# Gate transposes and b2 behind the first expert's hidden products, and the next norm's statistics behind the last expert's additions

## The diff under test

The gate's transposes and the b2 products move on TensorE from ahead of expert 0 to behind its hidden products; ScalarE computes the exponential, then the six gelus of expert 0, then the gate's copies. The hardware loops over experts become written-out ones, without the copy of b1. The pair differences move on VectorE from behind the b2 additions to behind expert 0's additions, and GpSimd's sum over them moves from `node_products` into `mixture`. Behind each addition of the last expert VectorE runs the statistics of that block. In `node_products` each normalised block is announced by itself, the transposes wait for the blocks of their group alone, and the addition of the bias goes from VectorE to GpSimd.

```diff
@@ mixture, sync
-                with sp.Fori(0, EXPERTS // 2) as q:
...
+                for e in range(EXPERTS):
+                    if e >= 2:
+                        sp.wait_ge(expert_free, e - 1)
+                    sp.dma_start(w1[:, e % 2], weights(a["L0_ffn_W1"][e])).then_inc(expert_loaded[e % 2], 16)
+                    sp.dma_start(w2[:, e % 2], weights(a["L0_ffn_W2"][e])).then_inc(expert_loaded[e % 2], 16)
@@ mixture, tensor
+                def gate_and_b2():
+                    pe.wait_ge(gate_set, 1)
+                    for b in range(NB):
+                        if b >= 4:
+                            pe.wait_ge(gateT_set, b // 4)
+                        last = pe.transpose(tr_ps[(b // 4) % 2][0:EXPERTS, (b % 4) * NP:(b % 4 + 1) * NP],
+                                            gate[:, b, :], k.ident[0:NP, 0:NP])
+                        if b % 4 == 3 or b == NB - 1:
+                            last.then_inc(gate_turned, 1)
+                    pe.wait_ge(gateT_set, NCH)
+                    for b in range(NB):
+                        if b >= 3:
+                            pe.wait_ge(added, b - 2)
+                        pe.matmul(out_ps[b % 3][0:NP, :], gateT[:, b * NP:(b + 1) * NP], b2[:], start=True, stop=True
+                                  ).then_inc(out_ready, 1)
+
+                for e in range(EXPERTS):
+                    pe.wait_ge(expert_loaded[e % 2], 32 * (e // 2 + 1))
+                    for j in range(HID):
+                        hidden(e, e % 2, j)
+                    if e == 0:
+                        gate_and_b2()
+                    pe.wait_ge(hid_set, (e + 1) * HID)
+                    for b in range(NB):
+                        outward(e, e % 2, b)
+                    pe.wait_ge(out_ready, NB + (e + 1) * NB)
+                    pe.sem_inc(expert_free, 1)
@@ mixture, vector
+                for e in range(EXPERTS):
+                    for b in range(NB):
+                        vec.wait_ge(out_ready, NB + e * NB + b + 1)
+
+                        vec.wait_ge(added, e * NB + b + 1)
+                        vec.scalar_tensor_tensor(k.x[:, b, :], out_ps[b % 3][0:NP, :], gate[:, b, e:e + 1],
+                                                 k.x[:, b, :], ALU.mult, ALU.add).then_inc(added, 1)
+                        if e == EXPERTS - 1:
+                            vec.wait_ge(added, NB * (e + 1) + b + 1)
+                            vec.bn_stats(k.stats5[:, b, :], k.x[:, b, :]).then_inc(stats_set, 1)
+                    if e == 0:
...
@@ mixture
+            @block.gpsimd
+            def _(gp):
+                ch = Chain(gp, edges_steps)
+                gp.wait_ge(pairs_set, 2 * NB)
+                for d in range(1, NB):
+                    ch.step(gp.tensor_tensor(k.edges_of[:], k.pairs[:, 0, :] if d == 1 else k.edges_of[:],
+                                             k.pairs[:, d, :], ALU.add))
@@ node_products
                 def _(gp):
-
-                    ch = Chain(gp, pool_steps)
-                    ch.step(gp.tensor_tensor(edges_of[:], pairs[:, 0, :], pairs[:, 1, :], ALU.add))
-                    for d in range(2, NB):
-                        ch.step(gp.tensor_tensor(edges_of[:], edges_of[:], pairs[:, d, :], ALU.add))
+                    gp.wait_ge(loaded, 48)
+                    for b in range(NB):
+                        gp.wait_ge(xn_ready, b + 1)
+                        gp.tensor_tensor(k.x[:, b, :], k.x[:, b, :], bias[0:NP, :], ALU.add).then_inc(biased, 1)
...
-                    norm_rows(vec, ch, root_ready, root_done, k.x, k.xn, stats, mv, rstd, 1)
+                    for b in range(NB):
+                        ch.mark(vec.bn_aggr(mv[:, b, :], k.stats5[:, b, :]))
+                    ch.wait()
+                    ch.step(vec.tensor_scalar(rstd[:], mv[:, :, 1], LN_EPS, None, ALU.add))
+                    vec.sem_inc(root_ready, 1)
+                    vec.wait_ge(root_done, 1)
+                    ch.step(vec.reciprocal(rstd[:], rstd[:]))
+                    for b in range(NB):
+                        vec.tensor_scalar(k.xn[:, b, :], k.x[:, b, :], mv[:, b, 0:1], rstd[:, b:b + 1],
+                                          ALU.subtract, ALU.mult).then_inc(xn_ready, 1)
                     turned_out(vec, vec.tensor_copy, 0, tr_ps, xnT, free, ready)
...
-                    pe.wait_ge(steps, 3 * NB + 2)
-                    turn_rows(pe, tr_ps, k.xn, k.ident, free, ready)
+                    for n, (ci, kc) in enumerate(TURNS):
+                        b0, nb = COLS[ci]
+                        if kc == 0:
+                            pe.wait_ge(xn_ready, b0 + nb)
+                        if n >= 2:
+                            pe.wait_ge(free[n % 2], n // 2)
...
```

More of the change, by code:

```diff
@@ L1097 @@
 FC = FF // P
[L1100 to L1110, removed]
 def turned_out(engine, copy, parity, tr_ps, dst, free, ready):
@@ L1597, in mixture @@
         b1 = k.sbuf("moe_b1", [P, EXPERTS, FC], F32, c)
-        b1_now = k.sbuf("moe_b1_now", [P, 2, FC], F32, c)
         w1 = k.sbuf("moe_w1", [P, 2, KC, FF], F32, c)
@@ L1617, in mixture @@
         hid_ready, hid_set, out_ready, added = S("hid_ready"), S("hid_set"), S("out_ready"), S("added")
-        centred, b1_set = S("centred"), S("b1_set")
+        centred, stats_set, edges_steps = S("centred"), S("stats5_set"), S("edges_of_steps")
         pairs_loaded, pairs_set = S("pairs_loaded"), S("pairs_set")
-        ITEMS = [("hidden", j) for j in range(HID)] + [("out", b) for b in range(NB)]
         with nc.Block() as block:
@@ L1631, in _ @@
                 sp.dma_start(pair_sums[:].rearrange("p b n -> p (b n)"), k.pair_sums).then_inc(pairs_loaded, 16)
-                with sp.Fori(0, EXPERTS // 2) as q:
[L1633 to L1639, removed]
+                for e in range(EXPERTS):
[3 more added lines that the diff above has]
+                    sp.dma_start(w2[:, e % 2], weights(a["L0_ffn_W2"][e])).then_inc(expert_loaded[e % 2], 16)
             @block.tensor
             def _(pe):
-                pe.sem_inc(expert_free, 2)
                 pe.wait_ge(wo_loaded, 16)
@@ L1713, in _ @@
                 act.activation(gate[:], gate[:], ACT.Exp).then_inc(gate_exp, 1)
[L1714 to L1729, removed]
+                act.wait_ge(gate_loaded, 64)
+                for e in range(EXPERTS):
+                    for j in range(HID):
+                        ci, m = divmod(j, FC)
+                        b0, nb = COLS[ci]
+                        act.wait_ge(hid_ready, e * HID + j + 1)
+                        act.activation(hidT[:, e % 2, m, b0 * NP:(b0 + nb) * NP], mm_ps[j % 2][:, 0:nb * NP],
+                                       ACT.Gelu_apprx_tanh, bias=b1[:, e, m:m + 1]).then_inc(hid_set, 1)
+                    if e == 0:
+                        for n, (b0, nb) in enumerate(COLS):
+                            act.wait_ge(gate_turned, n + 1)
+                            act.activation(gateT[:, b0 * NP:(b0 + nb) * NP], tr_ps[n % 2][0:EXPERTS, 0:nb * NP],
+                                           ACT.Copy).then_inc(gateT_set, 1)
             @block.vector
@@ L1751, in _ @@
                     vec.tensor_tensor(k.x[:, b, :], k.x[:, b, :], out_ps[b % 3][0:NP, :], ALU.add).then_inc(added, 1)
[L1753 to L1767, removed]
+                for e in range(EXPERTS):
+                    for b in range(NB):
[6 more added lines that the diff above has]
+                            vec.bn_stats(k.stats5[:, b, :], k.x[:, b, :]).then_inc(stats_set, 1)
+                    if e == 0:
+                        vec.wait_ge(pairs_loaded, 16)
+                        for b in range(NB):
+                            vec.tensor_copy(k.pairs[:, b, 0:1], pair_sums[0:NP, b, 0:1]).then_inc(pairs_set, 1)
+                            vec.tensor_tensor(k.pairs[:, b, 1:NW], pair_sums[0:NP, b, 1:NW],
+                                              pair_sums[0:NP, b, 0:NW - 1], ALU.subtract).then_inc(pairs_set, 1)
@@ L1768, in _ @@
+                vec.wait_ge(stats_set, NB)
                 vec.wait_ge(added, NB * (EXPERTS + 1))
                 vec.wait_ge(pairs_set, 2 * NB)
+            @block.gpsimd
[5 more added lines that the diff above has]
+                                             k.pairs[:, d, :], ALU.add))
@@ L1782, in node_products @@
             bias = k.sbuf("gnn_bias", [P, D], F32, c1)
-            stats = k.sbuf("stats5", [NP, NB, 6], F32, c1)
             mv = k.sbuf("mv5", [NP, NB, 2], F32, c1)
@@ L1790, in node_products @@
             ready, free = S("tr_ready5"), [S("tr_free_v5"), S("tr_free_a5")]
-            pool_steps = S("pool_steps5")
+            xn_ready, biased = S("xn_ready5"), S("x_biased")
             beta_ready, beta_set, alpha_ready, alpha_in = S("beta_ready"), S("beta_set"), S("alpha_ready"), S("alpha_in")
@@ L1811, in _ @@
                     ch = Chain(vec, steps)
-                    norm_rows(vec, ch, root_ready, root_done, k.x, k.xn, stats, mv, rstd, 1)
```

(25 more changed lines are left out.)

## The program it belongs to

```python
# x: 1250 nodes x 512, after the first graph part
hx = _layernorm(x); ...                       # attention gives y = o @ Wo
gate = softmax(y @ gate_W + gate_b)           # 8 experts
hid  = gelu(einsum('bnd,edf->bnef', y, W1) + b1)      # 512 -> 256 per expert
eo   = einsum('bnef,efd->bned', hid, W2) + b2         # 256 -> 512
x    = x + einsum('bned,bne->bnd', eo, gate)
xn   = _layernorm(x)                          # second graph part
alpha, beta = xn @ wc, xn @ wn
gamma = segment_sum(beta[dst], src) / counts[:, None]
x = x + alpha + gamma + bias
```

## Baseline

| | |
|---|---|
| time, median of 3 runs | 3298.26 us (3297.33 to 3301.16) |
| the profiled execution's own time | 3301.52 us |
| its span in the profile | 3299.6 us |
| busy: TensorE, VectorE, ScalarE, GpSimd | 2894.1, 2112.1, 1847.6, 1404.2 us |
| hidden products of all experts (L1668), x384 | 139.1 us |
| outward products of all experts (L1676), x320 | 139.4 us |
| additions of the experts (L1766), x80 | 60.1 us, 751 ns each |
| pair differences (L1756), x10 | 14.3 us, 1455 ns each |
| products with wn and wc (L1844), x160 | 36.0 + 36.0 us |

### Its profile

How to read it: one execution, slowest core, us unless ns; L and a number is a source line. 1 busy time by engine, 2 the same in 40 slices (tenths; PEclk the granted TensorE clock), 3 DMA queues, 4 the chain that set the end, 5 groups by cost and what they waited for, 6 DMA issues and landing times. The chain is left out here.

```text
span 3299.6 us, 35879 instructions
## 1 busy us (share of the span) xinstructions
PE 2894.1 (88%) x8017; PEld 1240.3 (38%) x8017; DVE 2112.1 (64%) x3348; ACT 1847.6 (56%) x4926; POOL 1404.2 (43%) x1542
## 2 busy tenths in 40 slices
PE   3989887799998799999889999869999999996998
PEld 1333333233334333333333333434355554443443
DVE  7888873788985489888388898463555512225142
ACT  4666643899994799997589999423222311111001
POOL 5777760677772377775077777100111100002010
PEclk9999998999999899999999999989899979998995
DMA  6777760777772477775177777210101010000000
GB/s 200 210 210 211 210 174 23 224 207 206 210 210 79 161 205 210 210 207 166 38 241 204 211 210 208 84 45 0 29 16 21 11 65 26 25 25 29 6 22 10
DMA packets 153379, 417.41 MB, mean 127 GB/s; under 512 B 37975, under 2 KB 46634, under 8 KB 152879
## 3 DMA queue, kind: packets, MB, share of 16 engines
q0 software_dynamic: 109632, 358.78, 37.7%
q1 hardware_dynamic: 42210, 53.84, 5.2%
q10 hardware_dynamic: 1338, 2.62, 0.2%
HBM read 393.77 MB, written 16.75 MB: 124 GB/s over the span
## 5 line engine op out<-in xcount | busy, mean ns | idle before, releaser
L696 POOL DMA_INDIRECT gathered_rows<-node_table,src_i x1368 | 1295.3, 947 | 736.3 <-DMA node_table<-xe 305.1
L962 PE MATMUL sum_ps<-gathered_rows,one_hot_dst 128*128 128x512 f32 x2736 | 1334.4, 608 | 100.2 <-PE sum_ps L962 36.9
L725 DVE SCALAR_TENSOR_TENSOR gathered_rows<-we_ps,weight_neg,gathered_rows 128x512 f32<-128x512 f32 x1368 | 975.4, 746 | 170.7 <-DMA gathered_rows<-node_table,src_i 113.3
L962 PEld LDWEIGHTS sum_ps<-gathered_rows,one_hot_dst 128*128 128x128 f32 x2736 | 485.6, 190 | 607.2 <-issue 533.9
L870 ACT ACTIVATE hT<-iota_src_odd,pair_src_neg 128x1251 bf16<-128x1251 int16 x360 | 478.4, 1329 | 89.8 <-PE mm_ps L1070 89.3
L885 ACT ACTIVATE dst_distance<-iota_dst,dst_neg 128x128 f32<-128x128 f32 x1368 | 527.9, 386 | 0.0
L737 DVE TENSOR_TENSOR agg<-sum_ps,agg 125x512 f32 x684 | 468.3, 685 | 76.7 <-PEq L965 71.7
L893 ACT ACTIVATE one_hot_dst<-dst_distance 128x128 f32<-128x128 f32 x1368 | 406.1, 297 | 146.8 <-PE sum_ps L962 140.4
L1070 PE MATMUL mm_ps<-hT 128*128 128x417 bf16 x1080 | 250.6, 340 | 80.1 <-PE sum_ps L962 19.9
L1070 PEld LDWEIGHTS mm_ps<-hT 128*128 128x128 bf16 x1080 | 81.0, 96 | 399.2 <-issue 161.2
L1766 DVE SCALAR_TENSOR_TENSOR x_nodes<-out_ps,gate,x_nodes 125x512 f32<-125x512 f32 x80 | 60.1, 751 | 211.8 <-PE out_ps L1676 211.8
(11 more groups left out here) (316 smaller groups left out, 2593.0 us busy)
## 6 DMA issues: line engine op xcount, KB each, us to landing
gathered_rows<-node_table,src_i POOLq DMA_INDIRECT x1368, 3.7
node_table<-xe SPq DMA_DIRECT2D x40, 256.0 KB, 2.0
gine_w<-in_L_gnn_W SPq DMA_DIRECT2D x8, 1024.0 KB, 14.3
moe_w<-in_L_ffn_W SPq DMA_DIRECT2D x16, 512.0 KB, 4.4
pair_sums<-sums_of_pairs SPq DMA_DIRECT2D x1, 3127.5 KB, 10.8
pair_sums_in<-pair_sums SPq DMA_DIRECT2D x1, 3127.5 KB, 12.0
q_and_peak<-qT SPq DMA_DIRECT2D x8, 312.5 KB, 3.3
k_and_one<-kT SPq DMA_DIRECT2D x8, 312.5 KB, 4.4
```

The lines of the kernel that those rows point to most:

```text
L696: gp.indirect_dma_start(out=rowsb[:, s, :], out_offset=None, in_=k.node_table[:, :], in_offset=bass.IndirectOffsetOnAxis(ap=k.src_i[:, t:t ...
L725: vec.scalar_tensor_tensor(rowsb[:, s, :], we_ps[:], k.weight_neg[:, t:t + 1], rowsb[:, s, :], ALU.mult, ALU.max).then_inc(mixed, 1)
L962: pe.matmul(sum_ps[g % BANKS][:], hot[:, s, :], rowsb[:, s, :], start=(j == 0), stop=(j == TG - 1)).then_inc(slot_free, 1)
```

## Expected

TensorE was taken to set the pace in the experts, waiting at the gate and, longer, before the norm transposes. Terms 2 + 1.5 + 20 = 23.5 us off, 3298.3 to about 3274.5; range 3264 to 3284.

## On the chip

New time over old: 0.991, so faster.

The kernel takes 3269.45 us (median of 4 runs, 3265.45 to 3272.67) against 3298.66 us for the kernel before on the same chip: ratio 0.991, 95% interval 0.9893 to 0.9927. That is 29.2 us less. The profiled execution spans 3265.1 us against 3299.6, so 34.5 us lie between the two traces.

The account below looks back on a forecast made before the run.

Parts of the forecast that it names:

- main term: Norm stage behind the last expert, TensorE's second and larger wait of 28.4 us: net 20 us off.
- 22 off and 3 back: Norm stage: four normalised blocks some 6 us after the last expert, 22 us off; VectorE's ten blocks and weights return 3.
- late landing of the weights: Norm stage: the weights of 2 MB may land only near 3018, part of the about 3 us coming back.
- strongest case for a slower kernel: Expert additions: GpSimd stretches about ten to 2.76 us (+10 us) and the clock falls twice more: 3306; slower 0.02.
- the clock falling twice more, at 11 us each: Part of the slower case: two further clock falls add 22 us to 3274 + 10, giving 3306.
- the slow stretch moves along, not shrink: Gate and expert 0: slow clock set in during narrow gate products would only shift; new order gains about 2 us.
- 6.4 us of softmax, transposes and copies off and about 4.5 us back: Gate: 6.4 us hidden under hidden products; alternating transposes and copies cost about 3.5 us, the last b2 addition about 1.
- the b2 products' 0.87 us each: b2 matmuls against 0.44 for outward ones of the same width: slow clock had set in during the narrow gate products.
- Constant waits: Expert loops: constant waits instead of loop registers give about 1.5 us more.

## Afterwards

### Why the prediction was right, and where a step was wrong

The forecast was 3274.5 us, from 3264 to 3284, faster with a chance of 0.95; the kernel takes 3269.45 us (3298.3 less the forecast's 23.5 us is 3274.8, a slip that changes nothing). Direction, range and main term held; one step was wrong, and two gains, 1.9 and 4.8 us in the traces, were not foreseen. Another 1.2 us lie ahead of the gate products, in code that is unchanged; there the traces differ by up to 3.7 us from kernel to kernel and run to run.

**The main cause.** The time was won in the norm stage behind the last expert, because GpSimd's sum of the pair counts no longer runs beside VectorE's normalisation. With this sum alone moved in the kernel before, the ten normalisations took 4.65 us instead of 18.4 and the kernel 3286.4 us against 3300.9. With the sum alone put back in the changed kernel, they took 24.5 us and the kernel 3294.1 us. The stage, from the last outward product to the first product with wn, lasted 37.8 us before, 23.4 with the sum alone moved, 38.8 with everything but the sum's move, and 16.6 with all of it. The statistics behind the additions and the block-wise start are thus worth 6.9 us, but only once the sum is out of the way. Beside the sum the two engines kept step, one normalisation of 2.76 us on VectorE to one addition of 2.72 us on GpSimd. The Trainium skill, page "SBUF — State Buffer", section "Who interferes with whom", names two cases in which a VectorE operation waits for GpSimd: the fast mode that `tensor_scalar` can enter, and two inputs in SBUF beside a GpSimd operation that reads SBUF. The trace agrees for the first (a `tensor_scalar` of one block took 0.46 us alone and 2.76 beside the sum), and the one-input statistics, 6.03 us in both cases, agree with the page's other half.

**Twenty us from this stage, said as 22 off and 3 back.** Measured: 22.6 us less idle time ahead of the transposes (28.4 to 5.8), 1.3 us back between them and the product with wn (9.5 to 10.8 us), so 21.3. (The forecast's own terms give 19, not the 20 it went on with.) The late landing of the weights that was feared did not occur: bias and weights were there at 3003.9, 5.6 us ahead of their use. The strongest case for a slower kernel was that GpSimd's sum, now beside expert additions, would stretch those as well. It ran from 2761.9 to 2786.3, and all 80 additions took 750 to 752 ns; each has one input in PSUM, one block in SBUF and a factor. That case also had the clock falling twice more, at 11 us each; it fell once more.

**The wrong step: "the slow stretch moves along, not shrink", with a gain of 2 us for the new order.** The stretch from the gate products to expert 1 became 5.4 us shorter. Of these, 3.0 us are waits of TensorE between products (7.1 us before, 4.1 after). The forecast had 6.4 us of softmax, transposes and copies off and about 4.5 us back, which leaves 2; 4.1 us came back, and it had left out the 0.6 us wait for the last gelu ahead of the outward products. With the order alone put back, the waits were 7.1 us again and the stretch 74.5 us instead of 70.9.

The clock did not do what was said. It was at 0.50 in one piece of about 40 us before, and in two pieces of about 10 and 20 us after, with full clock between. The change puts wide hidden products of 128 rows right behind the narrow gate products, and the clock rose 3 us into them (5.9 us in one of five traces with this order). It fell again 1.8 us into the b2 products, which are 8 rows high. That all this cost about what an unchanged slow stretch would have cost is luck: hidden products 1.4 us and b2 products 1.7 us shorter, outward products 2.8 us longer, in all 54.4 us instead of 54.7. The reordering by itself won nearly nothing from the clock.

What the height does was tested. With the new order and the b2 products filled with zeros to 128 rows, they took 8.85 us instead of 15.73 in both traces, the clock did not fall again, the three groups of products took 44.8 and 46.2 us instead of 54.4, and expert 1 started after 61.2 and 62.9 us instead of 70.9. So the second fall needs the flat b2 products; the transposes and handoffs ahead of them, which were the same, did not bring it by themselves. The forecast had taken the b2 products' 0.87 us each for a mere consequence of the slow stretch that the narrow products leave. In the kernel before, TensorE was busy for 16.98 of 17 us in them and the clock stayed at 0.50, so they look to have prolonged it; no run filled them up in the old order. The Trainium skill, page "TensorE: Matmul & The Clock Gate", section "What's actually happening", says that the gate follows how busy TensorE has been recently. By that rule alone the b2 stretch would have been at full clock; here the measurement decides, and height counts.

**Not in the sum: 1.9 us in the gate products.** They took 12.41 us instead of 14.33, with unchanged code. In the kernel before, and with the sum alone moved in it (14.26 us), the clock fell 2.9 to 3.0 us behind their start; in all six traces with written-out loops, the one with the order put back included (12.63 us), it fell 4.7 to 5.0 us behind it. So this gain is not the order's, and why the fall came later stays open.

**Constant waits: forecast 1.5 us.** Experts 1 to 7 took 1.9 us less. In the kernel before, TensorE waited 0.7 us at each of three loop ends; without loops it did not.

**Not in the sum: 4.8 us behind the norm stage,** in the profiled execution. In the kernel before, the granted clock fell for some 7 us some 71 us behind the first product with wn, in twenty narrow products of 2 columns (the two windows around it read 0.64 and 0.72); after, it did not fall there. In both traces it fell for the rest of the kernel some 187 us behind the first product with wn, so the work that was ahead by then was left out of the slow rest. A second execution of the changed kernel showed the same 255.6 us without the short fall; the kernels with one part changed, either way, all showed it and took 257.4 to 260.5. Whether the change brings this or only shifts the work against the clock stays open; the median gain of 29.2 us is 5 us below that of the profiled execution.

### What to carry to other kernels

Before moving work off a waiting engine, see whether its operation is as long as the same operation elsewhere: a mean of 1.9 us with single ones at 0.46 points to another engine's work beside it, and moving that can be worth more than moving the operation. Gains in one chain do not add up: statistics and block-wise start were worth 6.9 us or nothing, by whether the sum ran beside them. Where flat products hold TensorE's clock down, reordering them may only move the slow time (54.7 us of products became 54.4); filling them with zeros to full height, where their operands are small, took it away (44.8 us), of which some 6 us reached the whole time. And add up waits and products apart before crediting a gain to the clock.

### What was not expected of the hardware

Products of 8 rows and 512 columns, back to back, ran at 0.50 to their end although TensorE was busy for 16.98 of 17.00 us; where full clock stood before them, it fell to 0.50 1.8 us into them. The same products with 120 rows of zeros ran at 1.00 and took 8.85 us instead of 15.73, in two traces of two. Beside GpSimd's sum a small operation of VectorE on ten columns took 2.03 us instead of 0.17.
